# Two preactivated convolution layers on eight cores: TensorE's warm-up of 14 matmuls becomes 8 ahead of the first channel sums and 2 behind them

**Trace summary.** How to read it: one execution, slowest core, us unless ns; L and a number is a source line. 1 busy time by engine, 2 the same in 40 slices (tenths; PEclk the granted TensorE clock), 3 DMA queues, 4 the chain that set the end, 5 groups by cost and what they waited for, 6 DMA issues and landing times.

```text
span 111.5 us, 2057 instructions; the slowest of 8 cores (110.2 to 111.6 us)
## 1 busy us (share of the span) xinstructions
PE 98.1 (88%) x554; PEld 57.9 (52%) x554; DVE 96.9 (87%) x228; ACT 74.3 (67%) x195; POOL 67.4 (60%) x144
## 2 busy tenths in 40 slices
PE   4965976989999999999999999999999999967900
PEld 3734442634547455455475656755745755734500
DVE  2046978997899998999979999999999999999990
ACT  4023859999899999796993997987269377430000
POOL 5001507509367999269588797999707694899000
PEclk9999999999999999999999999999999999999998
DMA  2999999999995096999349959399594564989846
GB/s 58 231 242 294 335 320 349 341 327 337 333 337 227 6 182 121 200 263 364 144 80 189 228 175 187 131 399 265 144 257 81 212 122 101 408 159 331 331 189 265
DMA packets 6553, 25.81 MB, mean 231 GB/s; under 512 B 784, under 2 KB 784, under 8 KB 6544
## 3 DMA queue, kind: packets, MB, share of 16 engines
q1 hardware_dynamic: 5040, 19.79, 50.0%
q0 software_dynamic: 1504, 5.91, 27.9%
HBM read 10.36 MB, written 9.44 MB: 178 GB/s over the span
## 4 chain that ended last, share of the span: by engine, by line
PE 36%; DVE 26%; issue 13%; POOL 11%; DMA 6%; ACT 3%; DVEq 1%; SPq 0%; ACTq 0%; POOLq 0%
PE z_ps L428 25%; DVE z_ps L536 12%; POOL s_wide L367 11%; PE rows_ps L412 10%; DMA w_in<-w 6%; DVE x_sb L544 6%; DVE y_sb L536 2%; ACT s_rows L340 2%; PE stat_ps L403 1%; DVE wt L456 1%; DVE beta L517 1%; ACT s_rows L312 1%; DVEq L168 1%; DVE stat_ps L505 1%; DVE stat_ps L509 1%
## 5 line engine op out<-in xcount | busy, mean ns | idle before, releaser
L367 POOL PARTITION_BROADCAST s_wide<-s_rows x128 | 60.1, 590 | 33.3 <-ACT s_rows L340 29.1
L428 PE MATMUL z_ps<-x_sb,wt 128*128 128x288 f32 x256 | 73.2, 423 | 3.5 <-DVE x_sb L544 1.9
L428 PEld LDWEIGHTS z_ps<-x_sb,wt 128*128 128x128 f32 x256 | 45.1, 189 | 27.1 <-issue 10.3
L320 ACT ACTIVATE act_junk<-x_sb 128x1152 bf16<-128x1152 f32 x31 | 35.8, 1154 | 2.9 <-DVE x_sb L544 2.4
L536 DVE SCALAR_TENSOR_TENSOR z_ps<-z_ps,beta,s_wide 128x576 f32<-128x576 f32 x44 | 35.7, 817 | 0.9 <-POOL s_wide L367 0.3
L544 DVE TENSOR_TENSOR x_sb<-z_ps,x_sb 128x576 f32<-128x576 f32 x44 | 32.5, 750 | 0.4
L412 PE MATMUL rows_ps<-x_sb,summing 128*32 128x288 f32 x256 | 22.2, 418 | 1.5 <-ACT s_rows L312 1.1
L340 ACT ACTIVATE s_rows<-s_rows,s_bias,inv_var 128x288 f32<-128x288 f32 x32 | 19.0, 618 | 1.8 <-DVE s_bias L495 1.8
L312 ACT ACTIVATE s_rows<-rows_ps 128x288 f32<-128x288 f32 x32 | 12.8, 400 | 10.3 <-PE rows_ps L412 9.7
L536 DVE SCALAR_TENSOR_TENSOR y_sb<-z_ps,beta,s_wide 128x576 f32<-128x576 f32 x20 | 15.9, 810 | 0.9 <-PE z_ps L428 0.8
L412 PEld LDWEIGHTS rows_ps<-x_sb,summing 128*32 128x32 f32 x256 | 5.1, 107 | 13.6 <-issue 9.6
(11 more groups left out here) (27 smaller groups left out, 26.0 us busy)
## 6 DMA issues: line engine op xcount, KB each, us to landing
x_sb<-x SPq DMA_DIRECT2D x16, 576.0 KB, 16.7
out<-x_sb SPq DMA_DIRECT2D x15, 576.0 KB, 3.0
x_sb<-y_sb POOLq DMA_DIRECT2D x10, 576.0 KB, 5.3
w_in<-w SPq DMA_DIRECT2D x2, 448.0 KB, 9.5
out<-x_sb SPq DMA_DIRECT2D x2, 288.0 KB, 2.2
b_in<-b POOLq DMA_DIRECT2D x2, 3.5 KB, 8.1
```

What stands on the lines that cost most here:

```text
L320: nc.scalar.activation(act_junk[:, n % 2], x_sb[:, jobs[p][1]], ACT.Square, accum_out=x_sums[:, 1, column:column + 1]).then_inc(squared, 1)
L367: nc.gpsimd.partition_broadcast(s_wide[:, p % S_RING, ROW * j:ROW * (j + 1)], s_rows[row, p % ROW_RING], channels=C).then_inc(s_spread, 1)
L428: mm = nc.tensor.matmul(z_of(p, a)[:, k], wt[:, layer], unit_of(x_sb[:, g], a)[:, k], start=True, stop=True)
```

**Starting point.**

| | us |
|---|---|
| median of 2 runs | 115.34 |
| the two runs | 116.86, 113.83 |
| the profiled execution's own time | 113.54 |
| its page's span, slowest core | 111.5 |
| spans of cores 0 to 7 | 111.5, 110.2, 111.4, 111.4, 111.5, 110.2, 110.6, 111.6 |
| busy on the page's core: PE, DVE, ACT, POOL | 98.1, 96.9, 74.3, 67.4 |
| the 14 warm-up matmuls (L435), busy | 4.9 |

**Task.**

```python
def conv(x, kernel_w, kernel_b):                    # kernel_w (128*7, 128)
    kern = jnp.einsum('bchw,fc->bfhw', x, kernel_w) + kernel_b[None, :, None, None]
    kern = kern.reshape(B, 128, 7, H, W)
    return jnp.einsum('bchw,bokhw->bohw', x, kern)

def _gn(v, G=32, eps=1e-5):                         # last axis in 32 groups
    g = v.reshape(B_, H_, W_, G, C_ // G)
    m = jnp.mean(g, axis=(1, 2, 4), keepdims=True)
    s = jnp.var(g, axis=(1, 2, 4), keepdims=True)
    return ((g - m) / jnp.sqrt(s + eps)).reshape(v.shape)

x = x + conv(_gn(x), L0_conv_kernel_w, L0_conv_kernel_b)
x = x + conv(_gn(x), L1_conv_kernel_w, L1_conv_kernel_b)
```

**Patch.**

`WARM_UP` lists how many warm-up matmuls each call of `warm_up` issues, and `W_PE_PLACES` where the calls stand in TensorE's order. Before: 14 matmuls at -0.99, then the channel sums of the first group (-0.98), then its average (-0.96). After: 8 matmuls at -0.99, the sums, 2 matmuls at -0.97, the average. The matmuls themselves (128x128 weights, 512 columns of ones) are the same.

```diff
-W_PE_PLACES = {('warm up', 0): -0.99, ('rows', 0): 0.02}
+W_PE_PLACES = {('warm up', 0): -0.99, ('rows', 0): 0.02, ('warm up', 1): -0.97}
...
-WARM_UP = (14,)
+WARM_UP = (8, 2)
```

**Estimate beforehand.** The prediction took the slowest core as the metric, its first products waiting for the summed weights until 9.70 us. About +1.8 us for TensorE's low clock, less a gain of 0 to 0.3, made +1.5: 116.8 us, range 113.5 to 118.9.

**Effect.** Run time went up by 2.4%.

| | before | after |
|---|---|---|
| median of all executions, us | 115.55 (10) | 116.52 (11) |
| lowest, us | 113.61 | 116.26 |
| ratio to before, 95% interval | | 1.0235 [1.0196, 1.0274] |
| span of the slowest core in the page, us | 111.5 | 114.9 |
| PE, DVE, ACT, POOL busy, us | 98.1, 96.9, 74.3, 67.4 | 100.4, 97.0, 74.1, 67.4 |

By the ratio the change makes the kernel slower by 2.35%, about 2.7 us of 114, and the lower end of the interval lies just under 2%. The ratio sets the kernel after, without its execution of 129.25 us in which a whole die ran at a clock near 0.8, against the four quick executions of the kernel before (113.61 to 114.17 us), and leaves out the other six (115.52 to 117.77 us). Over all executions the medians are 0.97 us apart, only 0.8%; the last part of the experiments comes back to the executions of before near 115.5.

What follows compares the result with a forecast made beforehand.

Steps and rivals of the forecast that it cites:

- within 2%: Whole kernel: time within 2% of before, chance 0.63; slower by over 2% had 0.32, faster by over 2% 0.05.
- the size of the loss at TensorE's low clock level: First product to second average: 3.6 to 5 us at half pace on at least one core, 1.8 to 2.5 us lost.
- eight slow warm-ups would end just where the quickest core rose: Start of TensorE: eight warm-ups at 0.45 us each end near 5.2 us, where the quickest core's clock rose.
- The upper end of 2.5 us: First product to second average: three product units of 1.21 us and two row sums of 0.69, 5.0 us at half pace.
- Most of it: Kernel end: most of the 1.8 us lost arrives, as spans of cores 4 and 5 differ by 1.3 us like their warm-ups.
- a gain of 0 to 0.3 us: First channel sums and average: about 1 us earlier where weights come early; little counted, since the slowest core waits for weights.
- the terms of the sum: First ten microseconds: about +1.8 us from TensorE's low pace, less the small gain from earlier sums, giving +1.5 us.

**Why the prediction had the mechanism right and the size too small.**

The prediction said +1.5 us (1.3%) with "within 2%" as the likely verdict. Measured was +2.35% [1.96, 2.74], about 2.7 us, against the quick executions of the kernel before, and +0.97 us (0.8%) between the medians of all executions. The step that failed is the size of the loss at TensorE's low clock level, taken at 1.8 us where the slowest core lost 2.68.

**The main cause.** With 8 warm-up matmuls ahead instead of 14, four of eight cores started the first products with TensorE at its low clock level, 1.2 GHz. A product unit took 2.26 us there and 1.21 us before. Since the metric is the slowest core, one such core is enough. With the 14 ahead restored and the two between kept, every core of the profiled execution was at 1.21 or 1.22 us and the ratio to before was 1.0002 [0.9956, 1.0047]; with 8 ahead and none between, the time was 116.67 us, like the change's 116.52. So the cut brings the low level and the loss, with or without the two added matmuls. A second condition is that the weights come late: the four slow cores after started their products at 9.38 to 10.29 us, the four others, all at 1.21 us, at 7.79 to 8.15. Late weights alone don't do it: before, three cores waited for them until 9.36, 9.59 and 9.70 us and ran the products at 1.21.

**Right: eight slow warm-ups would end just where the quickest core rose.** The durations before showed it: 14 warm-ups in 4.97 us on one core and 6.28 us on another. After, the eight ended near 5.4 us on most cores. Of the four slow cores, two had then not risen at all (first sums 1.19 us instead of 0.69). Two others had risen (0.69 us) and fell again, at about 9 us, where the granted clock went from 1.00 to 0.50. One of these had been idle since 7.46 us. The other, the slowest core, had idled 1.57 us ahead of the sums but then worked from 6.99 to 8.83 us; its long wait for the weights (1.46 us) lies almost wholly behind the fall. A third core that ran its sums at 1.19 us had risen by its products: its data and weights came early, and TensorE hardly paused. The Trainium skill, "TensorE: Matmul & The Clock Gate", section "What's actually happening", says that the array stands at 1.2 GHz by default and after idling, and reaches 2.4 GHz after sustained work; the traces agree on the two levels, with 2.26 against 1.21 us for the same four matmuls, while on the slowest core the fall came right behind 1.70 us of work, not in an idle stretch. It also says that the moment of the rise varies, since it depends on where the first matmul falls in a free-running measurement; that agrees with 14 equal warm-ups taking 4.82 to 6.28 us on the eight cores of one execution. Why the rises lie that far apart no run here shows.

**Mis-sized: the loss at the low level.** The prediction took 1.8 to 2.5 us and then went by 1.8, half of the 3.6 us that the quickest core had needed to rise. Measured on the slowest core, from first products to second average: 8.32 us (10.29 to 18.61) against 5.64 (9.70 to 15.34), that is 2.68 us. The clock stayed low from about 9 us to nearly 16 us, so for about 5.5 us of products and sums, and half of that is lost. The other slow cores lost 3.06, 2.20 and 1.89 us by the same reckoning. It is the slowest core that counts, so the quickest rise was the wrong one to take. The upper end of 2.5 us was a slip in the sum as well: 5.0 us is how long that work takes at the high level, and at the low level the same work takes twice that, so 5.0 us was no limit to the low stretch.

**Mis-sized: how much reaches the end.** "Most of it" was all of it. The second average of the slowest core came 3.27 us later (2.68 from the pace, 0.59 from weights that landed later in this execution, which is chance), and its span grew by 3.3 us. Within the one execution after, the second average came at 17.92 us on core 4 and 13.89 on core 6, 4.0 us apart; their spans are 114.3 and 110.4, 3.9 apart. In these executions later work has no slack that takes up a late start.

**Wrong: a gain of 0 to 0.3 us to subtract.** The sums did start earlier (5.10 to 6.99 us against 6.38 to 7.84), but the cores that set the time waited for the weights: the first products started at 9.38 to 10.29 us on the four slow cores after, against 9.36 to 9.70 on the last ones before. These cores gain nothing, and they are also the ones whose clock was low, so the late weights and the low level come together.

**The base.** The prediction added its sum to 115.34 us, the median of two executions 3 us apart, and so gave 116.8; the median after is 116.52. That nearness is luck and hides the miss: the terms of the sum were read from a quick execution of before, these lie near 114 us, and the step from there is 2.7 us. Between the medians of all executions the step is 0.97 us, less than predicted, since the kernel before often has a late core as well. In 19 executions of before, nine took 113.6 to 114.7 us and the ten others had a core with a span of 113.3 us or more. That these late cores too ran at the low level is likely from the size of the step and their lower mean clocks, but no trace of such an execution was taken.

**What stays open.** Four warm-ups behind the average, with 8 ahead and 2 between, gave 1.0136 [1.0074, 1.0197]: part of the loss comes back. Its slowest core paid about 1 us for warm-ups that were still running when the weights were ready; how gain and cost add up over the cores was not measured. Nor is it known why 14 ahead and 2 between had no execution under 114.49 us, although only 1 of 80 core spans reached 113.0 us: without a late core it took 114.80 us in the median, and the kernel before 113.98. In its profiled execution the slowest core waited 0.52 us for a group of x and reached the second average at 16.07 us. So up to 0.8 us could be the price of the two added matmuls, or chance of the data's arrival. What makes a clock that has risen fall at one moment and not at another is open too.

**What to carry to other kernels.**

Size a warm-up by the core and the execution where the clock rises last, and by whether the engine stays at work until its first long run of matmuls; here the cores whose weights came late lost, and those whose weights came early did not. A warm-up that ends just where the quickest core rises loses on others. Read the level from the durations of equal matmuls (here 0.45 us for one warm-up on the core whose 14 took 6.28 us, and about 0.23 for the last six on one whose 14 took 4.97), on every core, and price a miss as half of the time spent at the low level, taken from the worst core and without slack if the start is on the path. When the times before scatter by more than the effect at stake, look at the spans of all cores of each execution before adding anything to a median.

**What the runs showed of the hardware.**

- The granted clock in the records does not show a low level that lasts from the start: core 4 after ran sums in 1.19 us and product units in 2.26 us with 1.00 granted throughout those stretches; cores 0 and 7, which had risen and fell, show 0.50 for the same 2.26 us. So in this kernel a core's mean granted clock near 1 did not mean a quick core (0.997 with a span of 114.3 us).
- A clock that had risen fell although TensorE had worked shortly before: on core 7 after, the sums, two warm-ups and the average kept it busy for 1.70 us between 7 and 9 us, behind an idle stretch of 1.57 us, and it stood at 0.50 from about 9 us. With four more warm-ups behind the average the same happened on a core that had idled 1.80 us ahead of its sums: it ran these four in 2.05 us.
- Two warm-ups added between the sums and the average, with 14 ahead, went with fewer late cores: 1 of 80 core spans of 113.0 us or more, against 13 of 152 without them, a rate at which about 7 of 80 would be expected. It is no gain in the undisturbed executions, whose median was 114.80 us with them and 113.98 without.
